# DLRM tower: product matmuls of one sample in four column strips, two rounds a tile, instead of two samples in two strips, four rounds a tile

**Trace summary.** How to read it: one execution, slowest core, us unless ns; L and a number is a source line. 1 busy time by engine, 2 the same in 40 slices (tenths; PEclk the granted TensorE clock), 3 DMA queues, 4 the chain that set the end, 5 groups by cost and what they waited for, 6 DMA issues and landing times.

```text
span 551.8 us, 12824 instructions
## 1 busy us (share of the span) xinstructions
PE 517.4 (94%) x4337; PEld 425.4 (77%) x4337; DVE 246.6 (45%) x501; ACT 256.3 (46%) x504; POOL 396.4 (72%) x415
## 2 busy tenths in 40 slices
PE   0776999999999999999999999999999999999996
PEld 0555788888888887888878887887878887788884
DVE  3654453625354343534335352543436353362544
ACT  3754555354454535445353633545453453533542
POOL 6777777777777777777777777777777777777700
PEclk9977999999999999999999999999999999999999
DMA  7886222222221222222222222222221222222200
GB/s 173 265 249 192 56 57 65 52 56 56 65 57 50 56 55 64 56 56 55 63 58 55 55 54 65 55 51 57 56 65 51 55 54 64 53 55 54 53 6 2
DMA packets 26553, 38.82 MB, mean 70 GB/s; under 512 B 12510, under 2 KB 16078, under 8 KB 26488
## 3 DMA queue, kind: packets, MB, share of 16 engines
q0 software_dynamic: 13152, 26.96, 19.2%
q1 hardware_dynamic: 10410, 9.95, 6.3%
q10 hardware_dynamic: 2926, 1.09, 0.8%
HBM read 37.96 MB, written 0.01 MB: 69 GB/s over the span
## 4 chain that ended last, share of the span: by engine, by line
PE 68%; POOL 16%; issue 6%; DMA 6%; ACT 1%; DVE 1%; DVEq 0%; SPq 0%; ACTq 0%
POOL gathered L331 16%; PE p_hid L712 15%; PE p_hid L714 15%; PE p_hid L713 15%; PE p_prod L784 10%; PE p_group L682 7%; DMA gathered<-tbl_dram,idx 4%; DMA w_stage<-w_dense_dram 2%; PE p_group L669 2%; PE p_group L670 2%; PE p_hid_t L749 1%; PE p_group L699 1%; ACT emb L380 1%; DVE w_low L495 0%; ACT emb_high L365 0%
## 5 line engine op out<-in xcount | busy, mean ns | idle before, releaser
L331 POOL DMA_INDIRECT gathered<-tbl_dram,idx x411 | 396.2, 964 | 127.4 <-issue 119.5
L712 PE MATMUL p_hid<-w_high,emb_high 128*128 128x512 f32 x424 | 181.1, 427 | 0.0
L714 PE MATMUL p_hid<-w_high,emb_low 128*128 128x512 f32 x424 | 168.6, 398 | 0.0
L713 PE MATMUL p_hid<-w_low,emb_high 128*128 128x512 f32 x424 | 167.3, 395 | 0.0
L510 DVE TENSOR_TENSOR emb_low<-p_group,emb_high 128x384 fp32r<-128x384 f32 x144 | 79.1, 549 | 150.9 <-ACT emb L380 150.4
L365 ACT ACTIVATE emb_high<-p_group 128x384 fp32r<-128x384 f32 x144 | 69.8, 485 | 152.8 <-PE p_group L682 135.5
L380 ACT ACTIVATE emb<-p_group 128x384 f32<-128x384 f32 x144 | 124.1, 863 | 0.0
L682 PE MATMUL p_group<-identity,gathered 128*128 128x128 f32 x411 | 73.4, 286 | 24.5 <-DMA gathered<-tbl_dram,idx 24.5
L714 PEld LDWEIGHTS p_hid<-w_high,emb_low 128*128 128x128 f32 x424 | 80.5, 190 | 19.0
L713 PEld LDWEIGHTS p_hid<-w_low,emb_high 128*128 128x128 f32 x424 | 81.4, 192 | 12.7
L712 PEld LDWEIGHTS p_hid<-w_high,emb_high 128*128 128x128 f32 x424 | 81.1, 191 | 12.1
(11 more groups left out here) (86 smaller groups left out, 368.1 us busy)
## 6 DMA issues: line engine op xcount, KB each, us to landing
fetched<-tbl_dram SPq DMA_DIRECT2D x640, 0.5 KB
w_stage<-w_dense_dram SPq DMA_DIRECT2D x27, 256.0 KB, 4.6
gathered<-tbl_dram,idx POOLq DMA_INDIRECT x411
pick_ids<-ids_rows_dram ACTq DMA_DIRECT2D x7, 125.0 KB
w_stage<-w_pairs_dram SPq DMA_DIRECT2D x3, 252.0 KB
w_stage<-w_dram SPq DMA_DIRECT2D x2, 256.0 KB, 3.8
w_stage<-tbl_dram SPq DMA_DIRECT2D x2, 250.0 KB
ctx_sb<-ctx_rows_dram ACTq DMA_DIRECT2D x14, 13.5 KB, 1.8
```

The lines of the kernel that those rows point to most:

```text
L331: pool.indirect_dma_start(gathered[:, slot, k, :], None, tables[f], bass.IndirectOffsetOnAxis(ap=idx[:, t, f:f + 1], axis=0),).then_inc(gr ...
L712: nc.tensor.matmul(dst, high, w_high, start=start, stop=False)
L713: nc.tensor.matmul(dst, high, w_low, start=False, stop=False)
L714: return nc.tensor.matmul(dst, low, w_high, start=False, stop=stop)
```

**Starting point.**

- time, median of 3 runs: 555.3 us (555.15 to 555.82)
- profiled execution: its own time, span: 553.77 us, 551.8 us
- TensorE (PE) busy: 517.4 us, 94%
- weight loads (PEld) busy: 425.4 us, 77%
- VectorE (DVE) busy: 246.6 us, 45%
- ScalarE (ACT) busy: 256.3 us, 46%
- GpSimd (POOL) busy: 396.4 us, 72%
- mean granted TensorE clock: 0.988 of full speed

**Task.**

```python
def _L0_rec_ref(embeddings):                                  # [2048, 27, 128]
    interactions = jnp.einsum('bfd,bgd->bfg', embeddings, embeddings)
    flat_interactions = interactions[:, _TRIU_I, _TRIU_J]     # i < j
    flat_embeddings = embeddings.reshape(B, -1)
    return jnp.concatenate([flat_embeddings, flat_interactions], axis=1)

e = jnp.stack([tbl_0[ids[:, 0]], ..., tbl_26[ids[:, 26]]], axis=1)
z = _L0_rec_ref(e)
h = jnp.concatenate([z, dense_ctx], axis=1)                   # [2048, 3823], float32
h = jnp.maximum(h @ W_top1 + b_top1, 0.0)
h = jnp.maximum(h @ W_top2 + b_top2, 0.0)
y = h @ W_top3
```

**Patch.** A product matmul takes one sample (32 stationary columns, of which 27 count, and 27 moving ones) and writes one of the four 32-partition strips; there are 128 a tile in place of 64. They come in two rounds of 64, each with a PSUM bank of its own, after the tile's last group and after group 0 of the next tile. `emb` holds 27 values a sample without padding; the 32 stationary columns reach into the next sample. A round is copied out of PSUM by one VectorE instruction on 128 partitions, and ScalarE copies nothing of it. Samples stay in their order, so the rearrangement of the context rows on the host and in the transposes of the pairs is gone. The gather ring has 8 groups. The last tile uses the same two banks as every other.

```diff
@@ -48,12 +48,12 @@
 
     FEATS = 3
     GROUPS = NF // FEATS
-    RING = 6
+    RING = 8
     SPLIT = 3
     SLOT = 32
     ROWS_Q = P // 4
-    HALVES = 2
-    ROUNDS = 4
+    QUARTERS = 4
+    ROUNDS = 2
     BLOCKS = ROWS_Q // ROUNDS
     WRAP = DELTAS
     WIDE = NF + WRAP - 1
@@ -128,7 +128,8 @@
         idx = sb("idx", [P, TILES, NF], I32)
         fetch_ids_sb = sb("fetch_ids_sb", [TILES, P], I32)
         gathered = sb("gathered", [P, RING, FEATS, D])
-        emb = [sb(f"emb_{k}", [P, P, SLOT]) for k in range(2)]
+        emb = [sb(f"emb_{k}", [P, P * NF + SLOT - NF]) for k in range(2)]
+        emb_rows = [e[:, 0:P * NF].rearrange("p (b f) -> p b f", f=NF) for e in emb]
         emb_high = sb("emb_high", [P, SPLIT, FEATS, P], F32R)
         emb_low = sb("emb_low", [P, SPLIT, FEATS, P], F32R)
         emb_high_f32 = emb_high[:].bitcast(F32)
@@ -184,7 +185,6 @@
         w_high_done = sem("w_high_done")
         group_high_done = sem("group_high_done")
         group_copied = sem("group_copied")
-        first_copied = sem("first_copied")
         inter_high_done = sem("inter_high_done")
         hid1_relu_done = sem("hid1_relu_done")
         hid1_high_done = sem("hid1_high_done")
@@ -192,7 +192,7 @@
         zeroed = sem("zeroed")
         w_low_done = sem("w_low_done")
         group_low_done = sem("group_low_done")
-        second_copied = sem("second_copied")
+        round_copied = sem("round_copied")
         rows_done = sem("rows_done")
         ctx_used = sem("ctx_used")
         pairs_placed = sem("pairs_placed")
@@ -237,8 +237,6 @@
         def occupant_before(t, n):
             return ORDER[ORDER.index((t, n)) - 2]
 
-        last_prod_bank = [p_prod[:, 0, :], p_prod[:, 1, :], p_hid1[(LAST - 1) % 2][:],
-                          p_hid1_t[:].rearrange("p c b -> p (c b)")]
         last_pairs_bank = [p_group[ORDER.index((LAST, GROUPS - 2)) % 2][:, 0, :], p_prod[:, 0, 0:P], p_prod[:, 1, 0:P]]
         last_hid1_t = [p_hid1_t, p_group[ORDER.index((LAST, GROUPS - 1)) % 2]]
         y_bank = p_group[ORDER.index((LAST, GROUPS - 2)) % 2][:, 0, :]
@@ -251,10 +249,9 @@
             return bass.AP(products, first * (ROWS_Q + 1),
                            [[WIDE * ROWS_Q, P], [ROWS_Q + 1, rows], [ROWS_Q, DELTAS]])
 
-        def round_products(t, r):
-
-            bank = last_prod_bank[r] if t == LAST else p_prod[:, r % 2, :]
-            return bank[:, 0:BLOCKS * 2 * NF].rearrange("p (k u c) -> p u c k", u=2, c=NF)
+        def round_products(r):
+
+            return p_prod[:, r, 0:BLOCKS * NF]
 
         def round_columns(r):
             return prod[:, :, r * BLOCKS:(r + 1) * BLOCKS]
@@ -370,14 +367,14 @@
                 wait(act, group_used, t * GROUPS)
                 nc.scalar.activation(next_high[:], next_bank_of(t), ACT.Copy).then_inc(next_high_done, 1)
                 wait(act, round_done, t * ROUNDS)
-                nc.scalar.activation(emb[(t + 1) % 2][:, :, PICKED], next_bank_of(t), ACT.Copy).then_inc(next_copied, 1)
+                nc.scalar.activation(emb_rows[(t + 1) % 2][:, :, PICKED], next_bank_of(t), ACT.Copy).then_inc(next_copied, 1)
 
             def copy_whole(t, g):
                 if g == 0:
                     wait(act, round_done, (t - 1) * ROUNDS)
                 f0 = g * FEATS
                 n = feats_in(t, g)
-                nc.scalar.activation(emb[t % 2][:, :, f0:f0 + n].rearrange("p b f -> p f b"),
+                nc.scalar.activation(emb_rows[t % 2][:, :, f0:f0 + n].rearrange("p b f -> p f b"),
                                      bank_of(t, g)[:, 0:n, :], ACT.Copy).then_inc(group_copied, 1)
 
             def group_copies(t, g):
@@ -394,12 +391,6 @@
                 if g == GROUPS - 1 and picks_start(t):
                     copy_next(t)
 
-            def copy_first(t, r):
-
-                act.wait_ge(round_done, t * ROUNDS + r + 1)
-                wait(act, rows_done, 2 * t)
-                nc.scalar.activation(round_columns(r), round_products(t, r)[:, 0], ACT.Copy).then_inc(first_copied, 1)
-
             def pairs_high(t):
                 act.wait_ge(pairs_transposed, t + 1)
                 wait(act, hid1_done, t)
@@ -444,11 +435,6 @@
             group_copies(0, 0)
             group_copies(0, 1)
             for k, (t, n) in enumerate(ORDER):
-                if n in (0, 1, 2, 3) and 1 <= t < LAST:
-                    copy_first(t - 1, n)
-                if t == LAST and n in (0, 1, 2):
-                    for r in {0: (0, 1), 1: (2,), 2: (3,)}[n]:
-                        copy_first(t - 1, r)
                 if k + 2 < len(ORDER):
                     ahead_t, ahead = ORDER[k + 2]
                     if (ahead_t, ahead) == (LAST, GROUPS - 2):
@@ -469,8 +455,6 @@
                     load_ctx(t + 1)
                 if n == 7 and t < LAST and picks_start(t + 1):
                     load_pick_ids(t + 1)
-            for r in range(ROUNDS):
-                copy_first(LAST, r)
             last_place_pairs(LAST)
             last_pairs_high(LAST)
             last_relu1(LAST)
@@ -510,16 +494,16 @@
                 nc.vector.tensor_tensor(emb_low[:, s % SPLIT, 0:n, :], bank_of(t, g)[:, 0:n, :],
                                         emb_high_f32[:, s % SPLIT, 0:n, :], ALU.subtract).then_inc(group_low_done, 1)
 
-            def copy_second(t, r):
-
-                dve.wait_ge(first_copied, t * ROUNDS + r + 1)
-                for h in range(HALVES):
-                    rows = slice((2 * h + 1) * SLOT, (2 * h + 2) * SLOT)
-                    nc.vector.tensor_copy(round_columns(r)[rows], round_products(t, r)[rows, 1]).then_inc(second_copied, 1)
+            def copy_round(t, r):
+
+                dve.wait_ge(round_done, t * ROUNDS + r + 1)
+                wait(dve, rows_done, 2 * t)
+                nc.vector.tensor_copy(round_columns(r), round_products(r).rearrange("p (k c) -> p c k", c=NF)).then_inc(
+                    round_copied, 1)
 
             def products_to_rows(t):
 
-                dve.wait_ge(second_copied, (t + 1) * ROUNDS * HALVES)
+                dve.wait_ge(round_copied, (t + 1) * ROUNDS)
                 wait(dve, pairs_placed, t)
                 nc.vector.transpose(products[:, 0:NF - 1, :], prod[:, 1:NF, :]).then_inc(rows_done, 1)
                 nc.vector.transpose(products[:, NF - 1:WIDE, :], prod[:, 0:WRAP, :]).then_inc(rows_done, 1)
@@ -596,20 +580,15 @@
                                                accum_out=y[:, t:t + 1]).then_inc(y_ready, 1)
 
             for e in emb:
-                nc.vector.memset(e[:, :, NF:SLOT], 0.0).then_inc(zeroed, 1)
+                nc.vector.memset(e[:, P * NF:], 0.0).then_inc(zeroed, 1)
             dve.wait_ge(zeroed, 2)
             group_low(0, 0)
             group_low(0, 1)
             for k, (t, n) in enumerate(ORDER):
-                if n in (0, 1, 2, 3) and 1 <= t < LAST:
-                    copy_second(t - 1, n)
-                if n == 3 and 1 <= t < LAST:
+                if n in (0, 1) and t >= 1:
+                    copy_round(t - 1, n)
+                if n == 1 and t >= 1:
                     products_to_rows(t - 1)
-                if t == LAST and n in (0, 1, 2):
-                    for r in {0: (0, 1), 1: (2,), 2: (3,)}[n]:
-                        copy_second(t - 1, r)
-                    if n == 2:
-                        products_to_rows(t - 1)
                 if k + 2 < len(ORDER):
                     ahead_t, ahead = ORDER[k + 2]
                     if (ahead_t, ahead) == (LAST, GROUPS - 3):
@@ -633,7 +612,7 @@
                 if n == "pairs" and t < LAST:
                     copy_hid1(t - 1)
             for r in range(ROUNDS):
-                copy_second(LAST, r)
+                copy_round(LAST, r)
             last_products_to_rows(LAST)
             layer3(LAST - 1)
             last_pairs_low(LAST)
@@ -686,18 +665,13 @@
                     last = nc.tensor.transpose(bank_of(t, g)[:, FETCHED % FEATS, :], fetched[:, n % 2, :], identity[:])
                 last.then_inc(group_transposed, 1)
 
-            def by_sample(columns):
-
-                return columns.rearrange("p (h k u) -> p h u k", h=HALVES, u=2)
-
             def transpose_pairs(t):
 
                 pe.wait_ge(pairs_placed, t + 1)
                 pe.wait_ge(ctx_used, t + 1)
                 wait_for_bank(t + 1, "pairs")
                 for c in range(3):
-                    last = nc.tensor.transpose(by_sample(bank_of(t + 1, "pairs")[0:K_PAIR, c, :]), chunk_columns(c),
-                                               identity[:])
+                    last = nc.tensor.transpose(bank_of(t + 1, "pairs")[0:K_PAIR, c, :], chunk_columns(c), identity[:])
                 last.then_inc(pairs_transposed, 1)
 
             def last_transpose_pairs(t, chunks):
@@ -705,8 +679,7 @@
                     pe.wait_ge(last_placed, 2 + c)
                     if c == 0:
                         pe.wait_ge(group_low_done, t * GROUPS + GROUPS - 1)
```

(32 more changed lines are left out.)

**Effect.** New time over old: 1.0054, so slower.

The changed kernel takes 557.73 us against 554.51 us for the kernel before, medians of 26 runs each: a ratio of 1.0054 (1.004 to 1.0068), so 0.54% slower, some 3.0 us, where 586 us had been forecast. (The ratios here are estimated over all executions, with a 95% interval; they can differ from the quotient of two medians by some 0.0009. The first fence is from the page of the changed kernel (engine, busy us, share of the span, number of instructions; then costliest groups, as in the earlier trace rows).

The account below looks back on a forecast made before the run. The prediction took TensorE to bound the kernel, with GpSimd close behind. From 555.3 us, plus 34 for products, minus 4.5 for transposes and plus 1 for the last tile gave about 586 us, range 550 to 617 us.

Parts of the forecast that it names:

- TensorE bounds the kernel: Fifth slice almost to the end: TensorE slices at 9 tenths, so product cost enters the time nearly one for one.
- 25 ns from one product instruction to the next, so plus 34 us: Product rounds: 4096 instructions at 25 ns, the middle of 16.7 and 33.4, take 102.4 us against 68.5, plus 34 us.
- Under 16.7 ns the gathers become the limit, and the time is about 550 us: Product rounds: four strips overlap well, TensorE shortens, at most 5.5 us of gather waiting comes off; faster had chance 0.15.
- The copies out of PSUM give nothing: Product copies: ScalarE loses 21.7 us, two VectorE copies replace eight; both engines are half idle, so no gain.
- the last tile loses about 1 us: Last tile: the second VectorE copy of products stands alone, plus about 1 us.
- Fewer rounds shorten the transposes behind them, minus 4.5 us: Transposes behind product rounds: 0.48 us there, 0.34 us elsewhere; 32 fewer rounds give minus 4.5 us.
- the deeper gather ring returns at most 5.5 us: Gather ring: can return at most GpSimd's 5.5 us of waiting for TensorE, nothing of it while TensorE limits.
- Slower, with a chance of 0.79: Whole kernel: the change makes it slower, chance 0.79, against 0.15 for faster and 0.06 for same.

**Why the prediction was wrong.**

**The main cause of what was measured.** The changed kernel is 0.54% slower because VectorE's one-hot comparisons (of the samples' ids with the table's row numbers, for the last feature) hold up more of GpSimd's gathers, and the gathers set the time up to tile 13 of 0 to 15. In the traces the gathers take 3.2 us more beyond their usual 0.943 us each, up to TensorE's last wait for one, and that wait ends 4.0 us later of a difference of 4.1 us; 0.6 us of it is a slower landing. With the comparisons of tiles 4 and later cut to 8 columns of 1 chunk the changed kernel went from 1.0054 to 0.9969 of the kernel before, and the kernel before with the same cut to 0.9957: of the 0.0054 between the two kernels 0.0012 is left, which is within the intervals of some 0.0018 on each. The rest is the balance of a stall of 2.16 us, in which TensorE waits for nothing shown, in the second of the two product rounds of the last tile (with layer 2 put between them, 0.0030 came back) and of what TensorE gained.

**"TensorE bounds the kernel", so that what the products cost it goes into the time nearly one for one.** This step failed. TensorE got 12.8 us shorter, which would have made 542 us by this step, and the kernel got slower. It was read from slices at 9 tenths. A TensorE that runs two groups ahead of its multiplication and waits under 2 us at a time looks busy in any slice, while it follows another engine. The chain of waits had it: in the kernel before it goes back to GpSimd's gathers at 208, 273, 337, 401 and 467 us. And the gathers leave no gap in GpSimd at all. The prediction added them up to 511.8 us, but 396.2 and 119.5 make 515.7, and with the first start at 2.8 us and the 5.5 us that GpSimd "waited for TensorE" that is 524.0 us, where the last gather ends. The 5.5 us are no waiting either, but 18 times the usual 0.3 us between two gathers. With half of the product matmuls of tiles 1 to 15 of the changed kernel left out, TensorE lost 22 us of work and the kernel 0.8%; TensorE's waits for gathers rose from 33.1 to 60.2 us.

**"25 ns from one product instruction to the next, so plus 34 us."** This is the term that put the forecast at 586 us, and it missed in its sign: the products took 57.4 us of TensorE, where 102.4 had been forecast and 68.5 counted before. A round of 128 instructions lasts 1.99 us on average, or (1.99 - 0.20) / 127 = 14 ns from one to the next, with 0.20 us for the length of one. Behind an idle stretch of 1 us a round of 128 took 1.29 us, (1.29 - 0.20) / 127 = 8.6 ns an instruction, while other rounds took up to 2.49 us for the same work. The idea of a cost of each instruction that columns don't change does not hold at 25 ns. The Trainium skill, "TensorE: Matmul & The Clock Gate", section "Wait — 56ns, not 53.3ns?", says that the distance between two starts never falls below about 25 ns; the 8.6 ns here, for matmuls in alternating column strips, stand against it, and the measurement decides.

**"Under 16.7 ns the gathers become the limit, and the time is about 550 us."** This was the prediction's way to a faster kernel. Its condition came true, with 14 ns, and the time did not, since the gathers were taken as a fixed length of 0.964 us. Their mean went to 0.976 us. Which gathers are held is a matter of some hundredths of a microsecond. In the kernel before the product rounds have a constant length, and the first comparison of five tiles begins 21.96 to 21.97 us after TensorE has got the group it waited for. Each time that is within 0.03 us of the start of a gather (233.74 us and 233.72 us, for one), and none of these five gathers was held. In the changed kernel the rounds vary, the distance is 21.1 to 22.8 us, and all five first comparisons hold a gather. In all the comparisons there hold up fourteen gathers after the first 60 us, with a mean of 1.40 us, where eight were held before, with a mean of 1.23 us. With the comparisons cut short and layer 2 between the last rounds the changed kernel measured 550.9 us. That this is near the 550 us is luck, as work was left out.

**"The copies out of PSUM give nothing; the last tile loses about 1 us, where the second copy stands alone."** The first fits: VectorE and ScalarE are 32 and 11 us less busy, and nothing in the chain of waits shows a gain from it. The size of the copy had been read wrong, as 128x864 where it is 128x432, 0.61 us each. ScalarE loses 11 us and not its 21.7 us of copies, because its writes into the unpadded `emb` went from 863 to 941 ns each. In the last tile the second copy lies under TensorE's layer 2 and costs nothing seen; the loss there was another, and larger: the stall of 2.16 us.

**"Fewer rounds shorten the transposes behind them, minus 4.5 us; the deeper gather ring returns at most 5.5 us."** The transposes' part was not measured by itself; the group's busy time fell by 2.0 us, from 73.4 to 71.4, and up to tile 13 such a saving turns into waiting. The ring of 8 in place of 6 groups changed nothing that the trace shows: GpSimd waited for TensorE 5.5 us before and 5.2 us after. It wasn't run by itself.

**Slower, with a chance of 0.79.** The kernel is slower, by 0.54%, and for another reason than the one given, so the sign is luck. If a change under 2% counts as the same, the outcome is "same", which had been given 0.06.

**What to carry to other kernels.**

Before a change to the busiest engine is priced, follow the chain of waits back and add up the engine behind it: a stream of equal pieces without gaps (here 411 gathers every 1.25 us) is the limit, even at 72% busy, and work saved elsewhere becomes waiting. An instruction of an engine that is half idle can still cost time if it holds up one of the limiting engine; look for pieces of that stream that last longer than the rest, and at what runs as they start. A kernel that sits on such an alignment by chance can lose it to any change of timing, so a difference of half a per cent says little about the edit itself until the collisions are taken out on both sides.

**What the runs showed of the hardware.**

**VectorE holds up a gather that begins under an instruction with two operands from SBUF, and under some with one.** The table counts, from 60 us on, the gathers that began while the VectorE instruction ran, with at least 0.2 us of it still to come, and their mean time.

| VectorE instruction | operands | before | after |
|---|---|---|---|
| one-hot comparison | two in SBUF | 10, 1.17 us | 14, 1.40 us |
| `hid_low` subtraction | two in SBUF | 5, 1.24 us | 5, 1.26 us |
| layer 3, `hid` times `w_rows` | two in SBUF | none | 4, 1.11 us |
| `emb_low` subtraction | PSUM and SBUF | 40, 0.945 us | 50, 0.945 us |
| copy of products | PSUM | 27, 0.944 us | 14, 0.944 us |
| transpose of products | one in SBUF | 15, 0.955 us | 11, 0.978 us |
| copy of products to `pairs`, 128x351 | one in SBUF | 2, 1.02 us | 4, 1.02 us |
| none under the whole gather | | 77, 0.944 us | 118, 0.945 us |

Of the two transposes only the shorter one, 128x416, lengthened gathers, to 1.07 to 1.11 us in four cases. So two operands in SBUF are not the only condition. One gather of the changed kernel under the second row's instruction:

```profile
192.75 0.67 DVE L542 TENSOR_TENSOR hid_low<-hid,hid_high 128x512 fp32r<-128x512 f32 x1
193.02 1.23 POOL L328 DMA_INDIRECT gathered<-tbl_dram,idx  x1 [0.30 <-issue]
```

The Trainium skill, "SBUF — State Buffer", section "Who interferes with whom", says that a VectorE instruction with two SBUF inputs contends with a GpSimd instruction that reads SBUF, and that whoever starts first decides who blocks. The trace agrees on the first, and on the second down to some hundredths of a microsecond: 1.99 us for the gather that began 0.04 us after a comparison, 0.94 us for the one that began 0.02 us before. Closer than that the starts in the trace don't decide. In the kernel before, a gather that began 0.03 us after a comparison took its usual time, and the comparison was the one that took longer, 1.29 us in place of 1.21:

```profile
297.63 1.29 DVE L586 TENSOR_TENSOR pick<-pick_ids,table_row_sb 125x1024 fp32r<-125x1024 int32 x1
297.66 0.94 POOL L331 DMA_INDIRECT gathered<-tbl_dram,idx  x1 [0.30 <-issue]
```

**A run of short matmuls stops after 182 instructions.** In the last tile 182 product instructions ran at 8.6 ns each ((1.76 - 0.20) / 181), and then TensorE stood for 2.16 us. A transfer of 16 KiB of the instruction queue lies at that time (536.56 to 537.78 us, the stall being 536.98 to 539.14), and over the kernel this queue moved 0.84 MB against 0.57 MB before. With 1.6 us of longer matmuls (layer 2) after the first 128 the stall was 0.59 us; it came after 181 instructions and ended 3.98 us after the first product, against 3.92 us. That the instructions ran out fits all of this, but no run shows it directly. The Trainium skill, "Runtime: NRT & Kernel Launch", section "Instruction fetch mechanics", describes a refill in blocks of 16 KiB; the 51 transfers of 0.84 MB here agree. Whether the uneven rounds, 1.62 to 2.49 us for the same 128 instructions, have the same cause stays open; the longest, at 280 us, ran at the full 2.4 GHz, so it isn't the clock.
